# Redrawing the order in which five engines serve two interleaved streams

**Profile.** One profiled execution on the slowest core, in us unless ns is written; L12 is line 12 of the kernel. 1 busy time (PEld: TensorE's weight loads), 2 busy tenths in 40 slices (PEclk: granted clock), 3 DMA queues, 4 the chain that ended last, 5 costly groups with the idle time before them and its releaser, 6 DMA issues. The chain is left out here.

```text
span 624.9 us, 8683 instructions
## 1 busy us (share of the span) xinstructions
PE 487.7 (78%) x3526; PEld 302.3 (48%) x3526; DVE 403.1 (64%) x650; ACT 228.8 (37%) x330; POOL 154.5 (25%) x122
## 2 busy tenths in 40 slices
PE   6687689898899999699998466657748676697880
PEld 3457367677555654344432122213425565575670
DVE  3963575644454343999979999997967845362331
ACT  3443363433431224334335432331513543454330
POOL 1020300000100003254546663362440022012203
PEclk9986785655689999799989688887869966599986
DMA  8940000000000000000160001000010000103111
GB/s 296 423 181 2 2 1 2 1 2 1 1 1 0 1 0 1 1 0 2 25 243 1 0 1 36 0 1 0 1 36 1 3 1 18 47 5 93 47 35 46
DMA packets 12630, 24.33 MB, mean 39 GB/s; under 512 B 1168, under 2 KB 8464, under 8 KB 12048
## 3 DMA queue, kind: packets, MB, share of 16 engines
q1 hardware_dynamic: 12080, 22.74, 10.1%
q0 software_dynamic: 512, 1.05, 0.6%
HBM read 21.30 MB, written 3.93 MB: 40 GB/s over the span
## 5 line engine op out<-in xcount | busy, mean ns | idle before, releaser
L447 POOL TENSOR_TENSOR KM<-V,BIG 128x1024 f32<-128x1024 f32 x32 | 87.8, 2745 | 102.6 <-ACT V L598 102.4
L1027 PE MATMUL banks<-SPLITS,select_b 96*128 96x512 bf16 (+1 forms) x112 | 45.2, 419 | 46.5 <-DVE KM L918 22.8
L398 POOL TENSOR_TENSOR RS<-VE,minus_half 128x4 f32<-128x4 f32 x16 | 18.3, 1145 | 250.3 <-DVE VE L673 250.3
L1027 PE MATMUL banks<-moe,BIG 128*128 128x128 f32 (+1 forms) x476 | 76.6, 311 | 3.6 <-DVE BIG L1013 3.3
L1027 PE MATMUL banks<-KM,second 128*128 128x512 f32 x128 | 71.7, 689 | 6.9 <-DVE KM L918 6.9
L913 DVE TENSOR_TENSOR_SCAN KM<-KM 128x1024 f32<-128x1024 f32 x32 | 75.6, 2367 | 1.8 <-POOL KM L447 1.7
L1027 PE MATMUL banks<-V,BIG 128*64 128x18 f32 (+2 forms) x1152 | 52.2, 234 | 21.7 <-ACT BIG L492 21.6
L492 ACT COPY BIG<-banks 128x1024 f32<-128x1024 f32 x36 | 36.3, 1011 | 80.1 <-PE banks L1042 80.1
L1027 PEld LDWEIGHTS banks<-V,BIG 128*64 128x64 f32 x1152 | 48.7, 176 | 35.0 <-ACT BIG L492 32.7
L1027 PEld LDWEIGHTS banks<-moe,BIG 128*128 128x128 f32 x476 | 58.9, 195 | 12.9 <-issue 11.4
L689 DVE TENSOR_REDUCE MX<-banks 128x16 f32<-128x1024 f32 (+1 forms) x36 | 43.9, 1218 | 33.0 <-PE banks L1027 32.9
(11 more groups left out here) (177 smaller groups left out, 641.9 us busy)
## 6 DMA issues: line engine op xcount, KB each, us to landing
moe<-in_w_dram SPq DMA_DIRECT2D x8, 512.0 KB, 11.4
KM<-in_ctx_keys_dram SPq DMA_DIRECT2D x2, 1024.0 KB, 16.3
moe<-in_w2b_dram SPq DMA_DIRECT2D x4, 512.0 KB, 7.8
late_x_rows<-in_zeros_dram SPq DMA_DIRECT2D x2, 704.0 KB, 18.7
V<-in_ones_at_dram SPq DMA_DIRECT2D x2, 576.0 KB, 7.2
V<-in_ctx_values_dram SPq DMA_DIRECT2D x2, 576.0 KB, 16.3
mid<-in_mid_dram SPq DMA_DIRECT2D x1, 1128.0 KB, 9.3
V<-in_wide_values_dram SPq DMA_DIRECT2D x2, 544.0 KB, 3.5
```

What stands on the lines that cost most here:

```text
L447: nc.gpsimd.tensor_tensor(states(s, n), key_copies(s, n).unsqueeze(1).broadcast_to([P, 2, TOK]), XU[s], ALU.mult).then_inc(sem["drive_read ...
L1027: return nc.tensor.matmul(out_, lhsT, rhs, start=start, stop=stop, skip_group_check=True)
```

**Timings so far.**

| what | before |
|---|---|
| time, median of 3 runs | 627.5 us (627.24 to 630.34) |
| the profiled execution's own time | 626.73 us |
| its span | 624.9 us |
| mean granted TensorE clock | 0.835 |
| PE busy | 487.7 us (78%) |
| DVE busy | 403.1 us (64%) |
| ACT busy | 228.8 us (37%) |
| POOL busy | 154.5 us (25%) |

**Computes.**

```python
x = _layernorm(x + _L0_attn_ref(x, ...))          # causal attention, 16 heads, rotary
x = _layernorm(x + _L0_xattn_ref(x, ctx, ...))    # attention over 64 context rows and x
x = _layernorm(x + _L0_ffn_ref(x, ...))           # mixture of 8 experts, top 2
x = _layernorm(x + _L1_attn_ref(x, ...))          # state-space layer, 16 states, scan over time
x = _layernorm(x + _L1_xattn_ref(ctx, x, ...))    # wide attention over the context, 8 heads
x = _layernorm(x + _L1_ffn_ref(x, ...))           # attention, then 8 experts, top 1
```

**Change tried.** The digits of all five strings are drawn anew. Each string keeps its length and its number of zeros and ones (PE 448 steps, ACT 278, DVE 498, POOL 99 and SP 19), and the order of the steps inside a stream is the generator's and stays. Only how the two streams alternate on each engine differs.

```diff
--- before.py
+++ after.py
@@ -25,23 +25,23 @@
 DSTATE = 16
 DTR = 64
 
-PE_TURNS = ("000111010001010110100010110111000001111010001011101000101110100010111010001010111100001010101000"
-    "000000000000101000000000000000001000000001001011111101000001100111111011101011001011000101000101"
-    "000110110001000010111000101000101000100001010001000010100010000101000111110011111111111111101111"
-    "011111111111111111111111111001111111010101011110100001100010101100000101111001011111110101001000"
-    "0000010100100000000000001011101100001111111111111111111111111111")
-ACT_TURNS = ("010001011100001110110001101000111100001111000011110000110111001001000101100010000000001100100000"
-    "100110001100001100001100001001000010101001001100100110011111111111111111111111110110110110001100"
-    "00110001011100010101100111111110000100001001000000000001110111000111111110111111111111")
-DVE_TURNS = ("000010111100001110100011000110111100001100110011110001000011100111000100101110101100011000111010"
-    "110000100111110011001100001101110100000000000010000000001011111011101011111111100011100010000000"
-    "001000100100000111000111000011100001100100001011000000110100000010100111101000000000001100100111"
-    "101011111101111110110011111110111011111011011101110100101111100000000101000101111010100001111000"
-    "011000111111010011100100100101110000001000000000011111111111101110110011111101111111111000010101"
-    "100001101111111111")
-POOL_TURNS = ("010100000011111001100000000000000000000011100001111110110111111111111001111000011111100001111000"
-    "111")
-SP_TURNS = ("0011101001001001111")
+PE_TURNS = ("000110110001010110100010101110100011011010001011010100101101010010110101001010111010001010100000"
+    "000100100010000000000100000000000000000000011011111101000001100111111011111010011011101111001011"
+    "011111111001000000100010000100001011000000110000010101101010001111011101111001110011001111011101"
+    "001101111001101111011111111111101011111100011011000010100010101100000011110101011111010010001010"
+    "1000001001010000000000010111111111111111111111111111111111000000")
+ACT_TURNS = ("010001011100001110101001110000111010001110100011101000110110101001000110101000000000001100100000"
+    "100110110000111010110000110010010011001011000111100111001111001111001101011111111110101101100000"
+    "01010001011100001011100111111100000100100010100000000011101111111111111111111111000010")
+DVE_TURNS = ("000001110110010110100011000101101101001100000111111100010010101011000001011100111100000101110011"
+    "101000010111001111001100000111101010000001000000000000001011111111100011111111100111000100001000"
+    "000000001100000111000111001110001101000101101110110110110100000000000010100100110110010101110111"
+    "011101001101110110101110100101011010111011001011101111001001110100000001100001011110000010110100"
+    "011000101110101110101100000111101010000000000001010111111110011101111001111111111111101100011111"
+    "111111001111100000")
+POOL_TURNS = ("010100011000111001100000000000000011100000111101101111010110110101111100111000011111100001111101"
+    "100")
+SP_TURNS = ("0011101001011101100")
 
 
 def columns(*pairs):
```

**After the run.** Slower: a run takes 2.6% more time than it did.

The changed kernel took 644.9 us (median of 5 runs, 639.9 to 647.6) beside 627.2 us before (626.8 to 630.3): the ratio is 1.026, with a 95% interval of 1.022 to 1.031. It is slower by 17.7 us by the medians. The profiled execution is the fastest of the five, 639.9 us with a span of 638.1 us, so the two traces differ by 13.2 us of span and not by all of the 17.7 us. Times of one order move by a few us from run to run and from chip to chip (before ran at 627.2, 632.3, 628.5 and 629.1 us in the four comparisons of this study), so kernels are compared with before of their own comparison, and stages by their traces. The ratios, unlike the medians, leave out executions that took over 1.5% more than the fastest of their kernel.

The account below looks back on a forecast made before the run. No single engine was taken to bound the kernel throughout; TensorE, VectorE and hand-overs between engines each bound stretches. Gains of 3.3, 1 to 2 and 3 us, about 7.5 of 627.5 us, gave 620 us, range 608 to 631 us.

Parts of the forecast that it names:

- the stretches in which one engine is full: Stretches such as 225 to 250 us (TensorE) and 350 to 375 us (VectorE), claimed to give no gain.
- VectorE's stall before stream 0's closing addition: At the end, VectorE waits 3.92 us at L1018 for a gather; the new order was to save 3.3 us.
- TensorE's wait for stream 1's sorted rows: TensorE's 3.21 us wait, perhaps filled with stream 0's held-back tiles for 2 us more; summed as 1 to 2 us.
- the closing store and gather: At the kernel's end, 2.07 and 2.48 us with the issues between them, claimed to keep their length, now on stream 0.
- 3 us from 450 to 550 us: Both engines idle about a quarter of these 100 us; an order meeting durations better should save about 3 us.
- one stretch as full: 225 to 250 us, where TensorE is busy throughout and VectorE for 8.34 us; no gain expected from full stretches.
- Its way to the other side: Stream 0's scan starts later, VectorE's 16.7 us idle at 225 to 250 us grows; about 635 us; slower's chance 0.18.

**Why the prediction was wrong.**

The prediction was 620 us and faster, with 608 to 631 us as its range; the kernel took 644.9 us.

In what follows the kernel is cut into three parts: the first up to the start of stream 0's state-space layer, the middle from there to the end of both streams' scans, and the last.

The main cause of the measured outcome is that GpSimd's product of keys and gains (L447) and VectorE's scans (L913) block each other, and in the new order VectorE is the one that waits. Before, stream 0's last scan ended at 372 us and stream 1's first began at 360 us, so both streams scanned at once for 12 us. In the new order stream 1's scans begin at 339 us and stream 0's last ends at 406 us, 67 us together, and one stream's product is often under way when the other's scan is issued. Scans and products met 21 times before and 24 times after; but before the scan had begun first in 20 of the 21 and GpSimd waited, which has time to spare (110.5 of 225.3 us busy), while after 10 scans were held up, against 2. The scans rose from 2367 to 2680 ns in the mean, and the middle part, in which VectorE was already busy for 204.5 of 225.3 us, rose to 247.7 us. With the new order in that part alone the kernel took 653.4 us beside 632.3 us; with the old order put back there alone, 614.3 us. With the product replaced by memsets of the same total length (2.37 us, the drive of the states left out) the part took 224.1 us in the new order and 223.4 us in the old. Of the 23.5 us that this took off the new order's middle part 19.8 are VectorE's busy time, 12.9 of them the scans and the rest other instructions that a product had held up; 3.8 are idle time.

Compared with before directly, the new middle part shows only 10.1 us more busy time of VectorE and 12.3 us more idle time. That split misleads, since the new middle part holds 14 fewer of VectorE's instructions: without the blocking it has 4.7 us less busy and 5.4 us more idle time than the old one, and the two nearly cancel.

Point by point:

- The prediction said that the stretches in which one engine is full give nothing. This is the step that failed. Those stretches were priced as a fixed sum of durations, which an order can only fill or not fill. But how long a scan or a product lasts depends on what the other engine does at that moment. Where both streams scan at once VectorE was busy for 65.97 of 67.20 us in the new order, and the same 40 instructions took 56.68 us once nothing blocked them. Over the whole middle part this cost 22.4 us.
- It said that VectorE's stall before stream 0's closing addition holds up stream 1's copies and that the new order takes 3.3 us off. The stall did go: in the trace after, eleven copies of stream 1 run without a gap for a gather between them, and the last comes 20.2 us after the first (594.7 to 614.9) and not 29.2 us (577.5 to 606.7). But the new last part as a whole was longer by 5.7 us (164.8 against 159.1 us with nothing else changed), so no gain of 3.3 us shows. With the new order in the last part alone stream 1's first copy came at 587.4 us, 9.9 us later than before, and the last copy of all at 612.2 us, 5.5 us later. TensorE's 1094 matmuls there were busy for 121.8 us at a mean granted clock of 0.78, against 114.3 us at 0.83. That fits a loss by the clock; no run held the clock and changed the order, so the clock's share was not isolated.
- It said that TensorE's wait for stream 1's sorted rows might be filled, for up to 2 us. It wasn't: 3.93 us against 3.21.
- It said that the closing store and gather keep their length. The total did, 18.6 against 18.2 us from the last copy, but not by the path it named: the chain after has no landing of a gather on it, but eight gather issues of 0.94 to 0.99 us in a row, four for each stream. That the sum came out the same is luck.
- It hoped for 3 us from 450 to 550 us by a better fit, and put the idle time there at about a quarter for both engines. By the windows of before TensorE idled for 30% of it and VectorE for 39%. The last part, to which most of that stretch belongs, grew by 5.7 us with its new order, so no gain shows.
- It gave no term to the first 240 us, where it named one stretch as full, and there the new order won the most: 15.7 us of trace with the first part alone new (240.5 to 224.8 us), and 21.7 us by the medians of the kernels (610.5 beside 632.3 us). TensorE's busy time fell by 13.5 us with the clock up from 0.80 to 0.87, so nearly all of it appears as faster matmuls and not as filled gaps.
- Its way to the other side was a later start of stream 0's scans with more idle time of VectorE ahead of them. The loss was in those scans, but by another mechanism: in the trace they began 14 us earlier (249.5 against 263.6 us), since the first part was shorter, and only 2.2 us later counted from the start of the middle part; they then took until 406 us in place of 372.

Summed by the traces: 16.4 us won, 22.4 and 7.2 us lost, 13.2 us slower in the span of the fastest execution.

**What to carry to other kernels.**

A schedule drawn from recorded durations is only as good as those durations are independent of the schedule. Before trusting one, look for pairs of engines whose instructions lengthen when they overlap (a group with a minimum and a maximum far apart, here 2226 and 4358 ns for one shape), and give the order a rule that keeps such pairs apart or lets the instruction of the fuller engine go first; neither was tried here. And test a redrawn order part by part, at cuts where both orders have issued the same steps: here the first part alone was 3.6% faster while the whole was 2.6% slower.

**What the runs showed of the hardware that was not expected.**

GpSimd's two-input product and VectorE's two-input scan, both on SBUF, run one after the other when they meet: 2.28 and 2.36 us alone, up to 4.37 and 4.43 us together, in either order of arrival. Whichever begins second waits. A GpSimd memset of 128x1024 (0.95 us) under the same scans leaves them at 2.28 us. VectorE's products that read one of their two inputs from PSUM (L899 and L918) ran under such a GpSimd product 78 times in the traces before and after and took 1.18 to 1.22 us each time, so they weren't held. This agrees with the exclusive lock that the Trainium skill describes in "SBUF — State Buffer", section "SBUF: two separate sides", and with its conditions, that VectorE's instruction has two inputs in SBUF and that GpSimd's reads SBUF. VectorE's normalization (L678, from SBUF to SBUF) was held up too: two of them took 2.71 us where a pair took 0.60 us elsewhere, under a product of 2.34 us. It reads a single large tensor, so two inputs in SBUF aren't the only case that waits (timelines of VectorE and GpSimd at 280 us of after):

```profile
280.30 2.71 DVE L678 TENSOR_SCALAR X<-R,MV,RS 128x128 f32<-128x128 f32 x2 [0.84 <-POOL RS L398]
```

```profile
280.58 2.34 POOL L447 TENSOR_TENSOR KM<-V,BIG 128x1024 f32<-128x1024 f32 x1
```

TensorE's mean granted clock over a part of the kernel followed the order of the instructions and was nearly the same each time: 0.78 to 0.81 in the first part in five traces with the old order, 0.86 to 0.89 in five with the new one, with the same 1834 matmuls. The windows in which they differ most, before and with the first part alone new:

```profile
100.00:125.00 25.00, 21.70 (x286) 17.75 (x284) 14.90 (x22) 9.84 (x10) 0.00 (x0) 0.57 0.01 1
125.00:150.00 25.00, 22.55 (x256) 18.43 (x254) 12.17 (x19) 9.29 (x11) 0.00 (x0) 0.50 0.01 1
```

```profile
100.00:125.00 25.00, 21.30 (x360) 17.74 (x354) 16.20 (x24) 12.90 (x13) 0.00 (x0) 0.77 0.01 2
125.00:150.00 25.00, 21.27 (x192) 17.49 (x192) 11.98 (x42) 7.48 (x10) 1.79 (x3) 0.63 0.00 1
```

A clock of 0.50 is the lower of the two levels, 1.2 GHz, for the whole window; TensorE was busy for 22.55 of its 25 us. The Trainium skill, in "TensorE: Matmul & The Clock Gate", section "What's actually happening", says that the gate sets the rate by how busy the engine was just before; in these rows the busy time is 22.55 us at 0.50 and 21.27 us at 0.63. Since the same matmuls are busy for longer at the lower clock, such a figure alone doesn't tell the clock ahead of time. Why the new order gets the higher clock in the first part and the lower in the last stays open.
